# Three PSUM score slots instead of two in the attention heads, and K projected through the bank of Q and V

## The diff under test

The bank of KPS becomes a third score slot, and the slots are taken in turn across heads (the running number of the chunk modulo 3). A score matmul waits for the exponential three chunks back, where it waited for the one two chunks back. K is projected into pbC. The first chunk of K waits until the last chunk of Q is copied out, and the first group of V until the last chunk of K is copied out, where it waited only for Q.

```diff
--- before.py
+++ after.py
@@ -1034,8 +1034,8 @@
     def vv(h): return A_V if h % 2 == 0 else A_V2
     def pr(h, i): return (A_PR, A_PR2, A_PR3, A_PR4)[(16 * h + i) % 4]
 
-    SLOT = [ns.scores[:, 0:512], ns.scores[:, 512:1024]]
-    KPS = ns.scores[:, 1024:1536]
+    SLOT = [ns.scores[:, 0:512], ns.scores[:, 512:1024], ns.scores[:, 1024:1536]]
+    KPS = ns.pbC
     CTX = ns.scores[:, 1536:2048]
 
     def g(gp):
@@ -1080,8 +1080,7 @@
                                       A[64:128, qf(h) + c * 512:qf(h) + (c + 1) * 512],
                                       start=True, stop=True))
             for c in range(CH):
-                if c > 0:
-                    te.wait_ge(ns.sEv.sem, hb_ev + ev_k(c - 1))
+                te.wait_ge(ns.sEv.sem, hb_ev + (ev_k(c - 1) if c > 0 else ev_q(3)))
                 for k2 in range(2):
                     te.matmul(KPS[0:64, 0:512],
                               A[:, A_KVK + par * 128 + k2 * 64:A_KVK + par * 128 + (k2 + 1) * 64],
@@ -1091,7 +1090,7 @@
                                      A[0:64, A_KP + c * 512:A_KP + (c + 1) * 512],
                                      start=True, stop=True))
             for tg in range(4):
-                te.wait_ge(ns.sEv.sem, hb_ev + (ev_v(tg - 1) if tg > 0 else ev_q(3)))
+                te.wait_ge(ns.sEv.sem, hb_ev + (ev_v(tg - 1) if tg > 0 else ev_k(3)))
                 for tv in range(4):
                     tt = tg * 4 + tv
                     for k2 in range(2):
@@ -1139,10 +1138,10 @@
                 chs = _chunks(i)
                 for k, (kc, N) in enumerate(chs):
                     seq = _CS[i] + k
-                    gabs = g0 + h * D_G + seq - 1
-                    if gabs > g0:
-                        te.wait_ge(ns.sG.sem, gabs)
-                    mmi = te.matmul(SLOT[seq % 2][:, 0:N],
+                    gseq = h * D_G + seq
+                    if gseq >= 3:
+                        te.wait_ge(ns.sG.sem, g0 + gseq - 2)
+                    mmi = te.matmul(SLOT[gseq % 3][:, 0:N],
                                     A[:, qf(h) + i * 128:qf(h) + (i + 1) * 128],
                                     A[:, kf(h) + kc:kf(h) + kc + N],
                                     start=True, stop=True)
@@ -1167,7 +1166,7 @@
                 ns.sEv.inc(se.copy(A[:, qf(h) + c * 512:qf(h) + (c + 1) * 512], ns.pbC[:, 0:512]))
             for c in range(CH):
                 se.wait_ge(ns.sMM.sem, hb_mm + 4 + c + 1)
-                ns.sEv.inc(se.copy(A[:, kf(h) + c * 512:kf(h) + (c + 1) * 512], KPS[:, 0:512]))
+                ns.sEv.inc(se.copy(A[:, kf(h) + c * 512:kf(h) + (c + 1) * 512], ns.pbC[:, 0:512]))
             for tg in range(4):
                 se.wait_ge(ns.sMM.sem, hb_mm + 8 + tg + 1)
                 ns.sEv.inc(se.copy(A[:, vv(h) + tg * 512:vv(h) + (tg + 1) * 512], ns.pbC[:, 0:512]))
@@ -1217,7 +1216,7 @@
                         pi, ph = (gt - 2) % 16, (gt - 2) // 16
                         se.wait_ge(ns.sVe.sem, B(ph, ve0, D_VE) + ve_nrm(pi, 0))
                     ns.sG.inc(se.activation(A[:, pr(h, i) + kc:pr(h, i) + kc + N],
-                                            SLOT[seq % 2][:, 0:N], AF.Exp,
+                                            SLOT[(h * D_G + seq) % 3][:, 0:N], AF.Exp,
                                             bias=ns.lgf[:, L_NM + par * 4 + k:L_NM + par * 4 + k + 1],
                                             scale=1.0,
                                             accum_out=ns.lgf[:, L_DEN + par * 4 + k:L_DEN + par * 4 + k + 1]))
@@ -1290,13 +1289,14 @@
                     if gt >= 2:
                         pi, ph = (gt - 2) % 16, (gt - 2) // 16
                         ve.wait_ge(ns.sSc.sem, B(ph, sc0, D_SC) + pi + 1)
+                    gsl = (h * D_G + seq) % 3
                     if k == len(chs) - 1:
                         off = i * 128 - kc
                         ns.ve_edge(ve, ve.tensor_tensor(
-                            SLOT[seq % 2][:, off:off + 128], SLOT[seq % 2][:, off:off + 128],
+                            SLOT[gsl][:, off:off + 128], SLOT[gsl][:, off:off + 128],
                             ns.tri_sb[:], op=AluOpType.add))
                     ns.sVs.inc(ve.reduce_max(ns.lgf[:, L_NM + par * 4 + k:L_NM + par * 4 + k + 1],
-                                             SLOT[seq % 2][:, 0:N], axis=AX, negate=True))
+                                             SLOT[gsl][:, 0:N], axis=AX, negate=True))
                 if i - 1 >= 0:
                     emit_fin(i - 1)
                 if i - 2 >= 0 and (i - 2) % 4 == 3:
```

## The program it belongs to

```python
q = _rmsnorm(x @ wq_a.T, q_a_ln_w) @ wq_b.T
q = q.reshape(B, S, H, QHD)                      # B,S,D = 8,2048,4096; H = 32; QHD = 64 + 64
kv = _rmsnorm(ckv, kv_a_ln_w) @ wkv_b.T
k_nope, v = (kv[..., :NOPE], kv[..., NOPE:])
q_pe = _apply_rope(_deinterleave(q_pe), cos[None, :, None, :], sin[None, :, None, :])
k_full = jnp.concatenate([k_nope, jnp.broadcast_to(k_pe[:, :, None, :], (B, S, H, ROPE))], axis=-1)
scores = jnp.einsum('bqhd,bkhd->bhqk', q_full, k_full) * softmax_scale
scores = jnp.where(causal[None, None], scores, jnp.finfo(scores.dtype).min)
attn = jax.nn.softmax(scores, axis=-1)
out = jnp.einsum('bhqk,bkhd->bqhd', attn, v).reshape(B, S, H * VD)
return out @ wo.T
```

## Where the time went without the edit

| What | Value |
|---|---|
| Time, median of 2 runs | 9491.08 us (9465.81 to 9516.36) |
| The profiled execution: its own time, and its span | 9286.51 us, 9285.0 us |
| Busy in the span: PE, DVE, ACT | 62%, 30%, 20% |
| 4000 to 5000 us, within the heads: PE, DVE, ACT busy | 496.42, 421.88, 395.65 us |
| Granted TensorE clock in that stretch | 0.58 of full speed |
| Start of the Q projection of one head and of the next | 4423.62 us, 4559.91 us |

### One profiled run, no edit

One profiled execution on the slowest core, in us unless ns is written; L12 is line 12 of the kernel. 1 busy time (PEld: TensorE's weight loads), 2 busy tenths in 40 slices (PEclk: granted clock), 3 DMA queues, 4 the chain that ended last, 5 costly groups with the idle time before them and its releaser, 6 DMA issues.

```text
span 9285.0 us, 88412 instructions; the slowest of 8 cores (9241.4 to 9285.0 us)
## 1 busy us (share of the span) xinstructions
PE 5721.0 (62%) x24916; PEld 2476.4 (27%) x24916; DVE 2761.7 (30%) x7995; ACT 1870.4 (20%) x4918; POOL 221.8 (2%) x422
## 2 busy tenths in 40 slices
PE   3389994465554444454454454454478877339999
PEld 1144441222222222222222222122133333114444
DVE  3410003312444444444444444444200000440000
ACT  0000000002344344334334334334200000000000
POOL 0000000000000000000000000000000000000000
PEclk7699997776555555555555555555688888669999
DMA  4056664111000000000000000000333333303333
GB/s 82 0 122 148 148 147 89 21 22 30 7 7 7 8 6 8 7 6 8 8 7 6 8 7 7 7 8 5 95 82 82 83 84 88 70 4 101 112 111 108
DMA packets 205021, 454.16 MB, mean 49 GB/s; under 512 B 27585, under 2 KB 49474, under 8 KB 204162
## 3 DMA queue, kind: packets, MB, share of 16 engines
q0 software_dynamic: 59696, 177.39, 10.8%
q1 hardware_dynamic: 135634, 237.57, 8.4%
q10 hardware_dynamic: 9216, 33.56, 1.2%
HBM read 439.92 MB, written 152.31 MB: 64 GB/s over the span
## 4 chain that ended last, share of the span: by engine, by line
PE 51%; DVE 18%; issue 11%; ACT 10%; DMA 7%; DVEq 1%; ACTq 1%; SPq 0%; POOL 0%; POOLq 0%
PE scores L581 10%; PE scores L1401 5%; DVE lgf L1298 5%; PE scores L1132 5%; ACT A L1219 4%; PE pbC L1068 3%; PE pbA L581 2%; PE pbC L581 2%; PE pbD L581 2%; PE pbB L581 2%; DMA Ff<-fw_wo 2%; PE scores L1145 2%; ACT A L1205 2%; DVE Dn L331 2%; DVE A L335 2%
## 5 line engine op out<-in xcount | busy, mean ns | idle before, releaser
L1145 PE MATMUL scores<-A 128*128 128x512 bf16 (+3 forms) x1280 | 605.1, 517 | 796.2 <-ACT A L1219 786.9
L1219 ACT ACTIVATE A<-scores,lgf 128x512 bf16<-128x512 f32 (+3 forms) x1280 | 792.2, 621 | 1457.7 <-DVE lgf L1298 939.3
L581 PE MATMUL scores<-A,Ff 128*128 128x512 bf16 x4096 | 889.3, 379 | 0.0
L1298 DVE TENSOR_REDUCE lgf<-scores 128x1 f32<-128x512 f32 (+3 forms) x1280 | 755.4, 607 | 216.9 <-PE scores L1145 161.6
L1120 PE MATMUL pbA<-ident_bf,A 128*128 128x128 bf16 x2304 | 345.3, 296 | 513.3 <-ACT A L1205 306.0
L1132 PE MATMUL scores<-A 128*128 128x512 bf16 (+3 forms) x1280 | 435.2, 516 | 221.4 <-ACT A L1205 221.4
L1401 PE MATMUL scores<-A,Ff 128*128 128x512 bf16 x2048 | 482.2, 401 | 114.4 <-DMA Ff<-fw_wo 114.4
L349 ACT ACT_TABLE_LOAD x3 | 3.8, 1283 | 2670.6 <-DVE rowA L323 2670.6
L581 PEld LDWEIGHTS scores<-A,Ff 128*128 128x128 bf16 x4096 | 401.2, 98 | 482.8
L1120 PE MATMUL pbB<-ident_bf,A 128*128 128x128 bf16 x2048 | 326.1, 298 | 265.0 <-DVE A L1278 135.1
L1145 PEld LDWEIGHTS scores<-A 128*128 128x128 bf16 x1280 | 139.6, 114 | 1148.0 <-issue 1138.9
(11 more groups left out here) (224 smaller groups left out, 6292.5 us busy)
## 6 DMA issues: line engine op xcount, KB each, us to landing
Cf<-x0t SPq DMA_DIRECT2D x128, 256.0 KB, 3.8
Ff<-fw_base POOLq DMA_DIRECT2D x64, 512.0 KB, 7.1
basebf<-Ff POOLq DMA_DIRECT2D x64, 512.0 KB, 5.0
x1t<-Cf SPq DMA_DIRECT2D x128, 256.0 KB, 5.9
Cf<-x1t SPq DMA_DIRECT2D x128, 256.0 KB, 3.4
Ff<-fw_wo POOLq DMA_DIRECT2D x64, 512.0 KB, 8.6
x2t<-Cf SPq DMA_DIRECT2D x128, 256.0 KB, 3.8
Cf<-x2t SPq DMA_DIRECT2D x128, 256.0 KB, 3.4
```

Of the source, the lines that this page charges most:

```text
L581: i = te.matmul(banks[c] if ob % 2 else banks[c][:, 0:512], Ff[:, (si % 2) * 2048 + k * 128:(si % 2) * 2048 + (k + 1) * 128], A[:, dglob * ...
L1145: mmi = te.matmul(SLOT[seq % 2][:, 0:N], A[:, qf(h) + i * 128:qf(h) + (i + 1) * 128], A[:, kf(h) + kc:kf(h) + kc + N], start=True, stop=True)
L1219: ns.sG.inc(se.activation(A[:, pr(h, i) + kc:pr(h, i) + kc + N], SLOT[seq % 2][:, 0:N], AF.Exp, bias=ns.lgf[:, L_NM + par * 4 + k:L_NM + p ...
L1298: ns.sVs.inc(ve.reduce_max(ns.lgf[:, L_NM + par * 4 + k:L_NM + par * 4 + k + 1], SLOT[seq % 2][:, 0:N], axis=AX, negate=True))
```

## On the chip

Change in run time: -2.0%.

The changed kernel took 9174.4 us (median of 11 runs, 9065.24 to 9336.33), the kernel before on the same occasions 9447.87 us (10 runs, 9275.92 to 9516.36). The ratio is 0.9795, with a 95% interval from 0.9702 to 0.9888: about 2% faster, and the interval leaves open on which side of 2% the gain lies. Each ratio here compares only the fast runs of the two kernels, while the medians include slow ones, in which the cores of a die ran at a lower granted clock, so the quotient of the two medians, 0.971, is another number. The profiled executions took 9286.51 us before and 9075.92 us after, 210.6 us less.

The account below looks back on a forecast made before the run. VectorE was taken to set the loop of the heads' long rows. Gaps of 286 us removed, less 62 us and 26 us given back, leave 198 us, about 200 us: 9491 - 200 = 9291 us, range 9200 to 9370 us.

Parts of the forecast that it names:

- About 286 us of VectorE's idle time for the third chunk are taken away: In the heads' three- and four-chunk rows, VectorE's waits, 129 us and 156.6 us, together 286 us, nearly all leave the path.
- 0.5 us is left in each four-chunk row: In the heads' four-chunk rows, the fourth chunk waits for the first exponential: 0.5 us, times 124, 62 us given back.
- The first V group, which now waits until the last chunk of K is copied out, starts 0.82 us later in each head: At each head's start, V waits for K's last copy: 0.82 us, times 32, 26 us given back.
- ScalarE and TensorE have slack in the loop that a row goes round: In the heads' long rows, both engines have slack, so nearly all of the 286 us should leave the path.
- Denser work might pull the granted clock down: In the heads, clock from 0.58 to 0.50, matmuls 16% longer, about 9630 us; chance of slower by over 2% 0.05.

## Review

### Why the prediction was right, and which terms were off

The main cause of the gain is shown: VectorE set the pace of the rows with three and four chunks, and in each it stood idle about 1.2 us for the scores of the third chunk, whose matmul waited for a slot until the first exponential was done. With the third slot, VectorE's idle time for scores within the rows fell from 302.7 us (141.1 in rows of three chunks, 161.6 in rows of four) to 64.3 us over 32 heads, and the heads' stage, from the first Q projection to the output projection, from 4462 to 4250 us. With the third slot alone, and K left in a bank of its own, the stage took 4223 us; with two slots and only the transposes moved ahead of the third chunk's matmul it took 4460 us, no gain, although the transposes went out nearly 2 us earlier.

The forecast was 9291 us from 9491 us, a ratio of 0.979; measured was 0.9795 (0.9702 to 0.9888). The median of 9174.4 us lies below the forecast in plain microseconds, and below the low end of its range, 9200 us; the kernel before, timed beside it, was lower too, 9447.87 us in place of 9491.08 us. Applied to 9491.08 us, the measured ratio gives 9296 us. That this is within 5 us of the forecast is luck, since the interval reaches from 9208 to 9385 us. The mechanism is better judged by the heads: 198 us were predicted and 212 us measured. Step by step:

- *About 286 us of VectorE's idle time for the third chunk are taken away.* There were 302.7 us. The forecast had read a stretch with 31 heads and taken VectorE's longest wait at a head's start, 13.9 us, for each of them, where the mean was 13.64 us.
- *0.5 us is left in each four-chunk row, where the fourth chunk now waits for the first exponential, 62 us in all.* Measured were 64.3 us, a mean of 0.50 us in 128 rows. The forecast's working gave 0.65 us for a last chunk of 512 columns, and those rows waited 0.70 us; 0.5 us for the mean was a guess, and a good one. With a fourth slot these waits vanished, and the stage fell by another 75 us.
- *The first V group, which now waits until the last chunk of K is copied out, starts 0.82 us later in each head, 26 us.* The idle 0.82 us is there, and the waits at the heads' starts grew by 27.6 us. With K's projection moved and nothing else, they grew by 27.8 us, and the stage grew by 41 us, not 26: the waits for the product with V grew by 13 us beside it. Putting K back while keeping three slots gained 27.4 us.
- *ScalarE and TensorE have slack in the loop that a row goes round.* They had enough: a three-chunk row fell from 6.83 to 5.45 us, by more than the 1.29 us of its gap, and with a fourth slot the four-chunk rows shortened again. But the loop does run through ScalarE: in every row VectorE also waits about 1.04 us for a small exponential of ScalarE, 531.3 us in all before and 533.3 us after. The forecast did not name this wait; it did not change, so it did no harm to the sum.
- *Denser work might pull the granted clock down.* It did not: it was 0.58 in the heads before, 0.59 after, and 0.60 with four slots. For this case the forecast put 2170 us of matmuls into the heads, where its own figures (496 us in 1000, times 32 heads of 136 us) give 2159 us and the trace of the kernel before shows 2153.8 us; nothing hangs on the difference.

What the sum left out were two terms of about one size and of opposite sign. VectorE's own busy time fell by 15.4 us, and the waits for the product with V grew by 16.0 us. The whole account of the heads is -238.4 (gaps) - 15.4 (VectorE's busy time) + 27.6 (start of V) + 16.0 (product with V) = -210.2 us; the stage of that core shrank by 213.2 us. The first three terms are tied to their causes by the runs: VectorE's busy time, for one, was 1868.7 us with the third slot alone and 1885.5 us with K moved alone, beside 1885.2 us before. The last is not. These waits grew by 12.8 us with K moved alone, by 14.1 us with the third slot alone, and not at all with four slots and K moved (521.9 us beside 522.1). The matmuls of that product had a mean of 516 ns before, 530 ns after, 523 ns with K moved alone, 529 ns with the third slot alone and 513 ns with four slots, and no run tells what slowed or sped them.

The Trainium skill, page "Perfetto Trace Analysis", section "Optimizing Tensor Performance", Matmuls, says that independent groups of matmuls should go round different PSUM banks, so that one is read out while the next is computed. The runs agree, with a size to it: a third bank for the scores, with nothing else changed, was worth 239 us over 32 heads, and a fourth, added to the changed kernel, 75 us. They add the other side too: moving K's projection out of its bank took 27 us of the 239 back, and K need not have been moved.

### What to carry to other kernels

When a ring of buffers feeds the engine that sets the pace, follow one round of the loop and look for the matmul whose start waits on a release late in that same round; its consumer's idle time, times the number of rounds, is what another slot can gain, and the rounds that need one chunk more than the ring holds keep a part of it. Here that was 0.50 us of about 1.2 us in the four-chunk rows. Before taking a bank from another use, see whether the two uses ever meet in time: here K's projection and the score slot never did, and sharing was free. Judge such a change by the length of its own stage in the trace, which agreed on the 8 cores within 0.3% in the kernels before and after (0.6% with the third slot alone), where the times of the whole kernel spread by 3%.

### What the runs showed of the hardware

A VectorE instruction that follows directly costs less than one that had to wait. Two maxima over 128x512 in a row take 1.28 us and three take 1.88 us, so a further one adds 0.60 us, while one that follows a wait shows 0.69 us. For the third maximum of the 128 four-chunk rows alone that is 128 x 0.09 = 11.5 us of the 15.4 us by which VectorE's busy time fell: removing a wait gave back somewhat more than the wait. Where the other 3.9 us come from stays open. The page "Vector Engine (DVE) Microarchitecture Reference" of the Trainium skill, section 5.2, gives 1.0417 ns a column and about 75 ns an instruction once the queue overlaps, measured there at 1024 to 8192 columns. By these figures 512 columns take 608 ns, an estimate; the 0.60 us of the trace agrees.

The length of the heads' stage hardly follows what moves the rest: with two slots, the readings of both kernels whose waits are alike (before, and with the transposes moved) stayed within 4458.4 to 4464.5 us on all cores, among them two on which the stage ahead ran at a granted clock of 0.78 to 0.79 and took 2349.0 and 2356.7 us in place of about 2210 us.
